# An audio tower layer: 46 exact token tiles, uneven groups and queries on partitions

**Profile.** One profiled execution on the slowest core, in us unless ns is written; L12 is line 12 of the kernel. 1 busy time (PEld: TensorE's weight loads), 2 busy tenths in 40 slices (PEclk: granted clock), 3 DMA queues, 4 the chain that ended last, 5 costly groups with the idle time before them and its releaser, 6 DMA issues.

```text
span 746.4 us, 18966 instructions
## 1 busy us (share of the span) xinstructions
PE 608.2 (81%) x4034; PEld 425.5 (57%) x4034; DVE 626.4 (84%) x5572; ACT 492.0 (66%) x1464; POOL 434.5 (58%) x972
## 2 busy tenths in 40 slices
PE   5999898888888888888898888888888889854322
PEld 4666666566666566666666656655666666533111
DVE  1111149999999999889989999989999998999995
ACT  2454757779787786867777778787587775662322
POOL 1010214485868677584857485857658483759484
PEclk9656979799999998989989899997799995785655
DMA  4000000001010100000010101010000000000000
GB/s 121 21 1 21 1 22 1 23 1 33 1 33 1 32 2 12 22 6 28 0 31 1 32 1 31 0 32 0 4 27 1 12 1 12 2 11 1 11 0 21
DMA packets 10059, 11.55 MB, mean 15 GB/s; under 512 B 1402, under 2 KB 7596, under 8 KB 9900
## 3 DMA queue, kind: packets, MB, share of 16 engines
q1 hardware_dynamic: 9964, 10.61, 4.9%
HBM read 7.59 MB, written 3.01 MB: 14 GB/s over the span
## 4 chain that ended last, share of the span: by engine, by line
PE 61%; ACT 14%; DVE 14%; issue 5%; POOL 4%; DMA 0%; ACTq 0%; SPq 0%; POOLq 0%; DVEq 0%
PE ps L327 13%; PE ps L396 9%; PE ps L285 8%; PE ps L335 7%; PE ps L348 7%; ACT probs L546 4%; DVE sims L744 4%; PE ps L359 3%; DVE best L742 3%; DVE best L747 2%; PE ps L313 2%; PE ps L304 2%; ACT L546 2%; ACT L598 2%; PE ps L292 2%
## 5 line engine op out<-in xcount | busy, mean ns | idle before, releaser
L744 DVE MATCH_REPLACE8 sims<-best,sims 128x64 f32<-128x64 f32 x768 | 152.3, 273 | 0.0
L327 PE MATMUL ps<-kT,q_even 32*92 32x92 f32 x512 | 98.8, 276 | 60.2 <-ACT probs L546 60.2
L776 DVE TENSOR_REDUCE negm<-ps 92x4 f32<-92x368 f32 x128 | 73.4, 578 | 87.3 <-PE ps L327 87.1
L914 POOL TENSOR_TENSOR cand<-best 128x32 f32<-128x32 f32 (+5 forms) x528 | 129.0, 281 | 28.4 <-DVE best L747 28.2
L396 PE MATMUL ps<-w_sim,xn2T 128*128 128x358 f32 x288 | 124.5, 547 | 7.2 <-ACT sims L593 6.6
L546 ACT ACTIVATE probs<-ps,negm 92x92 f32<-92x92 f32 x512 | 128.3, 336 | 2.6 <-DVE negm L776 2.4
L327 PEld LDWEIGHTS ps<-kT,q_even 32*92 32x92 f32 x512 | 66.4, 170 | 108.0 <-ACT probs L546 82.1
L747 DVE MAX8 best<-sims 128x8 f32<-128x64 f32 x768 | 105.2, 292 | 0.0
L593 ACT ACTIVATE sims<-ps 128x358 f32<-128x358 f32 x144 | 68.3, 477 | 54.8 <-PE ps L396 54.0
L742 DVE MAX8 best<-sims 128x8 f32<-128x64 f32 x768 | 103.8, 265 | 0.0
L744 DVE MATCH_VALUE_LOAD sims<-best,sims 128x8 f32 x768 | 103.5, 144 | 0.0
(11 more groups left out here) (107 smaller groups left out, 1337.5 us busy)
## 6 DMA issues: line engine op xcount, KB each, us to landing
xT<-x_dram SPq DMA_DIRECT2D x16, 372.0 KB, 3.0
out_dram<-out_sb SPq DMA_DIRECT2D x32, 64.0 KB, 1.5
out_dram<-out_sb SPq DMA_DIRECT2D x16, 56.0 KB, 1.7
qk<-qkpack_dram SPq DMA_DIRECT2D x1, 768.0 KB
w_tok<-wpack_dram SPq DMA_DIRECT2D x1, 256.0 KB, 2.7
w_att<-wpack_dram SPq DMA_DIRECT2D x1, 256.0 KB, 3.0
center<-wpack_dram SPq DMA_DIRECT2D x1, 64.0 KB, 2.6
ident<-wpack_dram SPq DMA_DIRECT2D x1, 64.0 KB, 2.7
```

Of the source, the lines that this page charges most:

```text
L327: last = mm(S[n % 2][0:NP, j * NP:(j + 1) * NP], q[r:r + 32, b * NP:(b + 1) * NP], kT[G % 2][r:r + 32, b * NP:(b + 1) * NP], start=True, s ...
L744: last = dve.match_replace(out=src, in_to_replace=best[:, t, p, h, 0:8], in_values=src, imm_value=TAKEN)
L776: dve.tensor_reduce(negm[:, n, :], S[n % 2][0:NP, 0:COLS].rearrange("p (j k) -> p j k", j=4), AX_X, ALU.max, negate=True).then_inc(max_rea ...
L914: last = tt(dst, sx, sy, ALU.add)
```

**Old kernel.**

| what | value |
|---|---|
| time, median of 3 (lowest, highest) | 750.15 us (743.17, 757.1) |
| span of the profiled execution | 746.4 us |
| ScalarE, GpSimd busy | 492.0, 434.5 us |
| top-k instructions on VectorE | 4,608 of 5,572, and their list loads |
| row maxima waiting for scores | 87.3 us in all |
| transposes of the exponentials and values, busy on TensorE | 72.9, 72.9 us |

**Reference program.**

```python
h = einsum('bpf,df->bpd', patches(x), W) + b               # 64 x 92 x 128
# attention: 8 heads of 16
n = layernorm(h)
Q, K, V = heads(n @ Wq + bq), heads(n @ Wk + bk), heads(n @ Wv + bv)
attn = softmax(einsum('bhqd,bhkd->bhqk', Q, K) / 4)
h = h + merge(einsum('bhqk,bhkd->bhqd', attn, V)) @ Wo + bo
# product keys
n = layernorm(h)
sim = einsum('pbnhd,hkpd->pbnhk', (n @ W_q) split in 2 x 8 x 64, keys)
sx, ix = top_k(sim[0], 16)
sy, iy = top_k(sim[1], 16)
scores, pk_idx = top_k((sx[..., :, None] + sy[..., None, :]).reshape(b, n, 8, 256), 16)
a = gelu(einsum('bnd,bnhkd->bnhk', n, down_embed[pk_idx]))
h = h + einsum('bnhk,bnhkd->bnd', softmax(scores) * a, up_embed[pk_idx])
```

**Modification.**

- Groups have 2, then fifteen times 4, then 2 sequences. Tiles are 46 exact stretches of 128 tokens across group borders; a set of tiles (1 to 3) is what a group completes.
- h and h2 of all tokens stay in on-chip memory; the copies `save_h` and `save_h2` go away. x has four buffers, and its loads run ahead.
- Attention values: the transposed exponentials are now the stationary operand, with 17 columns of v (16 and a one) streamed. The result has queries on partitions, so `ctx_back` (transposes) and `copy_cu` go away.
- GpSimd subtracts each key list's maximum before the sums (`less`), so the sums are exponentiated without a later shift. The exponentials are taken apart (`exp_cand`, `exp_top`), and the mark of a taken candidate is scaled through `rscaled` in place of a Relu on ScalarE.
- The down product has its own matmul and bank place; similarity matmuls are 2 x 512 columns for 3 x 358. k uses bank W0, the late stage bank W1.
- The loop is gone: all steps are unrolled. Row maxima stand evenly among the top-k blocks.
- The first group's front work stands ahead of the step list; loads and waits at the start are split up.

```diff
-GB = 4
-NG = BATCH // GB
-TILES = 3
-T0 = [0, 128, COLS - 128]
-SKIP = [0, 0, 2 * 128 - (COLS - 128)]
+SIZES = [2] + [4] * 15 + [2]
+GROUPS = len(SIZES)
+B0 = [sum(SIZES[:g]) for g in range(GROUPS + 1)]
+UNITS = [2 * n for n in SIZES]
+U0 = [2 * b for b in B0]
+NT = TOKENS // 128
+SETS = [list(range(B0[g] * NP // 128, B0[g + 1] * NP // 128)) for g in range(GROUPS)]
+RING, GRING = 2, 4
+XRING = 4
+TOPK_IN = {g + 2: SETS[g] for g in range(GROUPS)}
+LAST_STEP = GROUPS + 1
+def parts_of(g):
+    parts = []
+    for t in TOPK_IN.get(g, []):
+        parts += [("first", t, i) for i in range(6)]
+        if t:
+            parts += [("second", t - 1, i) for i in range(8)]
+    return parts
...
-            with step.engine.Fori(FIRST, LAST - 1, 2) as g:
-                step(g, FIRST)
-                step(g + 1, FIRST + 1)
...
             def values(g, n):
...
-                    last = mm(CT[32 * (h % 4):32 * (h % 4) + 32, at:at + NP],
-                              vx[G % 2][:, 2 * pair + b, h, :], probsT[n % 2][:, j, :], start=True, stop=True)
+                    at = (HEADS * b + h) * PV
+                    last = mm(CT[0:NP, at:at + PV], probsT[j % 2][:, i, :], vx[g % 2][:, 2 * pair + b, h, :],
+                              start=True, stop=True)
-            def ctx_back(g, pair):
-                for i in range(4):
-                    last = tr(W1[0:NP, i * 128:(i + 1) * 128], cu[:, pair, i * NP:(i + 1) * NP], ident[:])
...
+            def sim(t):
+                pe.wait_ge(xn2T_ready, SET_OF[t] + 1)
+                for k in range(2):
+                    wait(pe, sim_ready, 2 * t + k - 1)
+                    mm(FB[k][:], xn2T[:, SLOT[t], :], w_sim[:, k * HALF:(k + 1) * HALF],
+                       start=True, stop=True).then_inc(sim_ps, 1)
...
+            def exp_cand(t):
+                run(expc[:, SLOT[t]], cand[:, SLOT[t]], ACT.Exp).then_inc(cand_exp, 1)
+            def exp_top(k):
+                run(expt[:, slots(LATE[k])], top[:, slots(LATE[k])], ACT.Exp).then_inc(top_exp, 1)
...
+            for g in range(LAST_STEP + 1):
+                parts = parts_of(g)
+                units = range(U0[g] + 2, min(U0[g + 1] + 2, U0[GROUPS])) if g < GROUPS else range(0)
+                total = max(len(parts), 24)
+                for i in range(total + 1):
+                    for m, j in enumerate(units):
+                        if m * total // UNITS[g] != i:
+                            continue
+                        if j % 4 == 3 and j >= 7:
+                            invert_sums(j // 4 - 1)
+                        row_max(j)
...
+            def sums(t):
+                tt(less[:], best[:, at], best[:, at, :, :, 0:1].to_broadcast([128, 2, HEADS, TOPK]),
+                   ALU.subtract).then_inc(less_ready, 1)
...
-            def shift(e, t):
-                tt(shifted[:, t, 0:HEADS * NC].rearrange("p (h c) -> p h c", h=HEADS), cand[:, t, :, :],
-                   top[:, t, :, 0:1].to_broadcast([128, HEADS, NC]), ALU.subtract)
...
```

More of the change, by code:

```diff
@@ L65, in wait @@
 def wait(eng, sem, value):
-    if not (isinstance(value, int) and value <= 0):
+    if value > 0:
         eng.wait_ge(sem, value)
@@ L125, in build @@
[L125 to L151, removed]
+        ctx_raw = [sb(f"ctx_raw{i}", [NP, 2 * HEADS, PV]) for i in range(2)]
+        rl = [sb(f"rl{i}", [NP, 2 * HEADS]) for i in range(2)]
+        ctx_tok = sb("ctx_tok", [NP, MAXB, DM])
+        ctxT = sb("ctxT", [128, MAXB * NP])
@@ new lines, in build @@
+        hc2 = sb("hc2", [128, TS, DM])
+        ss2 = sb("ss2", [128, TS])
+        var2 = sb("var2", [128, TS])
+        rstd2 = sb("rstd2", [128, TS])
+        xn2 = sb("xn2", [128, TS, DM])
+        NS = TS * RING
+        xn2T = sb("xn2T", [128, NS, 128])
+        sims = sb("sims", [128, NS, NSIM])
+        qk = sims[0:DKEY, TS:NS, :].rearrange("p t c -> p (t c)")
+        best = sb("best", [128, NS, 2, HEADS, TOPK])
+        less = sb("less", [128, 2, HEADS, TOPK])
+        cand = sb("cand", [128, NS, HEADS, NC])
@@ new lines, in build @@
+        cand8 = sb("cand8", [128, NS, HEADS, NC8])
+        left = sb("left", [128, NS, HEADS, NC])
+        top = sb("top", [128, NS, HEADS, TOPK])
+        expc = sb("expc", [128, NS, HEADS, NC])
+        expt = sb("expt", [128, NS, HEADS, TOPK])
+        den8 = sb("den8", [128, TS, HEADS, 8])
+        den4 = sb("den4", [128, TS, HEADS, 4])
+        den2 = sb("den2", [128, TS, HEADS, 2])
+        den = sb("den", [128, NS, HEADS])
+        rden = sb("rden", [128, NS, HEADS])
+        rscaled = sb("rscaled", [128, NS, HEADS])
@@ L153, in build @@
+        u = sb("u", [128, NS, NC])
+        uT = sb("uT", [NC, TS, 128])
+        out_sb = [sb(f"out_sb{i}", [128, TS, DM]) for i in range(2)]
         W0, W1, S0, S1, PT, CT, F0, F1 = [bank(f"ps{i}") for i in range(8)]
@@ L222, in steps @@
-        def steps(step):
-            for g in range(-1, FIRST):
-                step(g, g)
-            with step.engine.Fori(FIRST, LAST - 1, 2) as g:
-                step(g, FIRST)
-                step(g + 1, FIRST + 1)
[L228 to L237, removed]
+        stored = [sem(f"stored{i}") for i in range(2)]
@@ L239, in own_wait, with cols_of, tile, slots @@
+        def cols_of(g):
+            return slice(B0[g] * NP, B0[g + 1] * NP)
+        def tile(t):
+            return slice(128 * t, 128 * t + 128)
+        def slots(tiles):
+            return slice(SLOT[tiles[0]], SLOT[tiles[-1]] + 1)
+        def gslots(tiles):
+            at = TS * (SET_OF[tiles[0]] % GRING) - SETS[SET_OF[tiles[0]]][0]
+            return slice(at + tiles[0], at + tiles[-1] + 1)
+        def slot_of(pos, count):
+            return pos * count // 8
         def own_wait(eng, passed):
@@ L254, in _ @@
[L254 to L274, removed]
+            def load_x(g):
+                wait(sp, tok_ps, g - XRING + 1)
+                sp.dma_start(xT[g % XRING][:, 0:SIZES[g]], x[:, B0[g]:B0[g + 1]]).then_inc(x_loaded[g % XRING], 16)
+            def store(k):
+                tiles = LATE[k]
+                sp.wait_ge(out_ready, k + 1)
+                rows = out_rows[128 * tiles[0]:128 * (tiles[-1] + 1), :].rearrange("(t p) d -> p t d", p=128)
+                sp.dma_start(rows, out_sb[k % 2][:, 0:len(tiles), :]).then_inc(stored[k % 2], 16)
@@ L276, in _ @@
+            sp.dma_start(w_down[:], wpack[:, C_DOWN:C_COL]).then_inc(ffn_loaded, 16)
+            sp.dma_start(w_up[:], up).then_inc(ffn_loaded, 16)
+            load_x(3)
+            for g in range(LAST_STEP + 2):
+                if g + XRING < GROUPS:
+                    load_x(g + XRING)
+                for k in LATE_IN.get(g - 1, []):
+                    store(k)
+            for i in range(2):
+                sp.wait_ge(stored[i], 16 * len(range(i, len(LATE), 2)))
         @block.tensor
@@ L297, in front_xnT @@
                 pe.wait_ge(xn_ready, g + 1)
-                for b in range(GB):
+                for b in range(SIZES[g]):
                     last = tr(W0[:, b * NP:(b + 1) * NP], xn[:, b, :], ident[0:NP, 0:NP])
@@ L375, in tail_center, with tail_xn2T @@
+            def tail_center(g):
                 pe.wait_ge(h2T_ready, g + 1)
-                for t in range(TILES):
-                    last = mm(W1[:, t * 128:(t + 1) * 128], h2T[G % 2][:, T0[t]:T0[t] + 128], center[:],
-                              start=True, stop=True)
+                for i, t in enumerate(SETS[g]):
+                    last = mm(W1[:, i * 128:(i + 1) * 128], h2T[:, tile(t)], center[:], start=True, stop=True)
                 last.then_inc(hc2_ps, 1)
-            def tail_xn2T(g, G):
+            def tail_xn2T(g):
@@ L401, in late_uT @@
+            def late_uT(k, g):
+                tiles = LATE[k]
+                if tiles[-1] == NT - 1:
                     pe.wait_ge(last_u, 1)
                 else:
-                    pe.wait_ge(u_ready, e + n + 1)
-                if has(G + 4):
-                    pe.wait_ge(v_ready, e + 5)
-                wait(pe, out_ready, e + n)
-                for t in tiles:
-                    last = tr(W0[:, t * 128:(t + 1) * 128], u[:, t, :], ident[:])
-                last.then_inc(uT_ps, 1)
@@ L411, in late_out @@
-            def late_out(e, n, tiles):
-                pe.wait_ge(uT_ready, e + n + 1)
-                pe.wait_ge(h2R_ready, e + 1)
-                for t in tiles:
-                    at = W0[:, t * DM:(t + 1) * DM]
-                    mm(at, uT[:, t, :], w_up[:], start=True, stop=False)
-                    last = mm(at, h2R[:, T0[t]:T0[t] + 128], ident[:], start=False, stop=True)
+                    pe.wait_ge(u_ready, k + 1)
+                pe.wait_ge(gel_ready, min(g, GROUPS))
+                wait(pe, out_ready, k)
@@ new lines, in late_uT, with late_out @@
+                for i, t in enumerate(tiles):
+                    last = tr(W1[0:NC, i * 128:(i + 1) * 128], u[:, SLOT[t], :], ident[:])
+                last.then_inc(uT_ps, 1)
+            def late_out(k):
```

(212 more changed lines are left out.)

909 lines of the change are left out of this document (377 added, 532 removed).

**Outcome.** The kernel now needs 13.3% more time.

The kernel after takes 841.99 us (median; 840.67 to 844.54) for 748.27 us of the kernel before in the same comparison: a ratio of 1.133, with a 95% interval from 1.127 to 1.140. It is slower by 13%, 94 us; the forecast was 709 us.

What follows compares the result with a forecast made beforehand. The prediction took VectorE as the limit for most of the run. From 750 us it took 22 (tiles), 20 (loop), 3 (head) and 2 (tail), giving 703, and added 6 for new waits: 709 us, range 684 to 738.

Steps and rivals of the forecast that it cites:

- VectorE is the limit where the change acts: From 110 to 400 us VectorE, busy 281.4 of 290 us, sets the pace; TensorE shows 254.4 at clock 0.90.
- the sum: Whole kernel: 750 - 22 - 20 - 3 - 2 = 703, plus 6 us for new waits, forecast 709 us.
- Two tiles fewer: VectorE's work on 48 tiles, 11 us a tile: two tiles fewer take away 22 us.
- The new values were to relieve TensorE: Attention values with queries on partitions relieve TensorE; nothing is counted for it while VectorE is full.
- Without the loop, 8 x 2.5 = 20 us were to return: Steps: 38.0 us outside the loop, 40.5 inside; without a loop 20 us may return, the least certain term.
- The first top-k was to start 20 to 25 us earlier: Head: half-size first group starts top-k 20 to 25 us earlier; its one-tile set gives back nearly 20; net 3 us.
- The way to the other side: TensorE, with less to do per step, gets clock 0.71; attention sets the pace, about 768 us; slower by over 2%: 0.05.

**Why the prediction was wrong.**

**The main cause of the measured outcome is two losses that outweigh what was saved: TensorE's clock, which the new values with their 17 streamed columns pull down, and the uneven groups, which add a whole step for a start of the top-k that is 6 us earlier.** Streaming up to 96 columns in the same matmuls (with the results spaced 32 columns apart and, to make room, three buffers of x for four) took the kernel after from 842.0 to 788.5 us, 53.5 us. With sixteen equal groups besides, it took 751.3 us, 37.2 us less again. Together that is 90.7 of the 93.7 us by which the change is slower. The grouping was tried only with the wide streams in, so its share of the loss with narrow ones was not measured by itself.

Without the two losses the change still gains nothing: 751.3 us is 1.004 of the kernel before. The kernel before with the wide values as its only change took 723.8 us. So the rest of the change, two tiles fewer included, comes out 25 to 27 us slower (by the ratios and by the medians), and what in it costs them was not taken apart. The old values put back into the kernel after took 891.2 us, but there their transposes stood behind the late stage's waits for one bank, so that run says nothing on the clock.

**That VectorE is the limit where the change acts** held before (281.4 us busy of 290, from 110 to 400 us) and not after (226.2 of 290). Its row maxima waited 193.9 us for scores, 87.3 before. All terms of the sum that were priced in VectorE's time were therefore priced on the wrong engine.

**Two tiles fewer were to take 22 us from the limiting engine.** VectorE's busy time did fall by 23.7 us, from 626.4 to 602.7, 6.3 us of it in the row maxima. The work went; the time did not, since VectorE had stopped being the limit.

**The new values were to relieve TensorE, counted at nothing while VectorE is full: the step that failed.** They do not relieve it. In the old form 1,024 instructions had 72.9 us of busy time, 71 ns each. The two heads of a pair stood in different 32-column strips of the array and ran side by side: in the unit at 182.89 us the matmuls start two at a time, 6 to 7 ns apart, and after the first pair one pair follows another every 79 ns. In the new form each needs 92 columns loaded, they start one by one, after the first every 82 ns (the unit at 453.78 us), and the 1,024 take 124.1 us. The Trainium skill, "TensorE: Matmul & The Clock Gate", Part 3, says that small matmuls placed in different column groups run at the same time; the pairs of starts in the old form agree.

Adding to this, the shorter streams lower the clock. From 110 to 600 us the granted clock went from 0.90 to 0.77; over the whole run it went from 0.830 to 0.734, which with two levels is 254 us at half clock before and 446 after. The rest of TensorE's work took longer with it: the 512 transposes of the exponentials, unchanged, are busy 80.1 us for 72.9. Not all of the fall is the streams': with up to 96 columns the clock from 110 to 600 us was 0.84, and it was 0.90 when, besides, one transpose that waited at the end of each step stood elsewhere.

That the clock, and not the loads, carries most of this is shown by the pair on the kernel before: with the new values alone it took 764.6 us, and with the same loads but up to 96 columns streamed 723.8 us, the clock at 0.86 and 0.91. The second one loads as much and streams more, so its direct cost is no smaller, and still it is 22.1 us faster than the kernel before. Most of those 22 us arise at the start, with the clock again: in the first 110 us it was 0.94 for 0.75 in the kernel before, and step 2 opened 18.9 us earlier. What the removed transposes and copies gave by themselves was not separated.

**Without the loop, 8 x 2.5 = 20 us were to return.** They did not: from step 3 to 13 a step without a loop took 43.3 us in the mean, for 39.9 before. The term took a difference in the clock for the loop's: a step outside the loop ran at 0.96 (178 to 216 us), one inside it at 0.87 (335 to 376 us), but the last step inside the loop, from 539.91 to 577.88 us, also had 0.96 and took 38.0 us, as long as the one outside. No run shows a cost of the loop itself; unrolling alone was not tried.

**The first top-k was to start 20 to 25 us earlier, for a net 3 us.** The first top-k instruction starts at 96.2 us for 99.6: 3.4 us earlier. The first group has half the units, but step 0, which holds them, took 37.2 us, for 35.3 us with all eight before; the front work of the next group and the folding of the keys stand in it all the same. The step of the first set, put at about 34 us, took 43.7, with one tile for VectorE where three stood. And seventeen groups need one attention step more than sixteen, which the sum had no term for. With wide streams the small first group was worth 5.9 us at the start of the top-k (89.2 us for 95.1), and sixteen equal groups gave 37.2 us in all, as the added step was gone.

**The way to the other side was named, with the right mechanism and the wrong reason, price and chance.** It said that TensorE "with less to do in each step" would be granted 0.71 and the kernel take 768 us, at a chance of 0.05. The clock did fall, to 0.77 from 110 to 600 us, but TensorE was not idle: it was busy 94% of that stretch. What had become less, as I read it, was the streaming that its busy time contains. The price left out that the new values cost busy time at either level, and that the number of steps grew.

**What is left.** With the wide streams in, TensorE still waited 1.5 us for GpSimd at the end of a step and then ran about 13 us at half clock, its densest matmuls among them. Moving the transpose that waited to the start of the next step, ahead of the token matmuls, with the output matmuls behind these, gave 18.7 us (788.5 to 769.8) and a clock of 0.90. That edit and the equal groups were not tried together.

**What to carry to other kernels.**

Before swapping the operands of a small matmul, count both sides: the columns that must be loaded, whether neighbours now run side by side in strips of the array, and how much streaming is left in a busy microsecond of TensorE. When the granted clock drops after an edit that "saved" work, stream more columns with the same weights as a test: it needs a few lines, and a kernel that gets faster by added work has named its cause. Do not expect a step with half of its main work to be half as long where each engine follows a list in order; read the duration of the first step first, and count the steps.

**What the runs showed that I had not expected.**

- At the full clock the four values matmuls of a unit (8 instructions) took 0.51 us in the old form (92 columns streamed, 32 loaded), 0.75 us in the new one with 17 columns streamed and 0.83 us with 96. Up to 5.6 times the columns cost 0.08 us. The loads of 92 columns hide nearly all of it: with 17 columns they are busy 123.0 us, beside 124.1 of the matmuls. These are the lines, of the kernel before, of after, and of after with wide streams:

```profile
182.89 0.51 PE L348 MATMUL ps<-probsT,vx 92*32 92x92 f32 x8
```

```profile
453.78 0.75 PE L391 MATMUL ps<-vx,probsT 92*92 92x17 f32 x8
```

```profile
461.34 0.83 PE L390 MATMUL ps<-vx,probsT 92*92 92x96 f32 x8
```

- A TensorE that is busy 7.61 of 8 us (455 to 463 us in the kernel after) can still lose the clock. The Trainium skill, "TensorE: Matmul & The Clock Gate", table "Why this matters for your kernels", advises against idle gaps between bursts of matmuls, and means longer ones than stood ahead of these falls. With wide streams the clock fell behind a wait of 1.5 us, which agrees in direction only; the fall near 464 us in the kernel after had no wait of even 0.4 us in the 7 us ahead of it.
- Where the clock falls counts as much as how long: about 13 us at half level cost more in front of the token and output matmuls, where the engine is dense, than they would among the scores, where it waits for ScalarE anyway. This is my reading of the 18.7 us from the moved transpose, and not shown: in that run fewer us were at half level as well (clock 0.90 for 0.84).
